# Attention outputs transposed and projected earlier in each slot, and the first half's state scan laid out anew

**Profiler page.** The page is one execution under the profiler, slowest core; times in us unless marked ns, Lnnn a source line. Parts: engine busy times, 40 slices in busy tenths (PEclk is TensorE's granted clock), DMA queues, the critical chain, the costliest instruction groups (busy, mean ns, idle before and its releaser), DMA issues.

```text
span 177.2 us, 3277 instructions; the slowest of 8 cores (174.4 to 177.2 us)
## 1 busy us (share of the span) xinstructions
PE 142.6 (80%) x917; PEld 126.4 (71%) x917; DVE 116.2 (66%) x225; ACT 74.5 (42%) x206; POOL 73.0 (41%) x82
## 2 busy tenths in 40 slices
PE   5837999899999999999979888686899606873623
PEld 5727989888989999999969786676888505542411
DVE  1175456686384494765443899935497999999541
ACT  2142178757566545453455938015106783000010
POOL 4055064804003000001389999923374992590000
PEclk9965699999999999999999999788559975678555
DMA  3999999000000000000177000000059000000000
GB/s 86 227 293 323 292 311 222 19 0 4 0 0 4 0 4 4 0 0 6 43 234 201 0 6 2 0 0 4 4 203 264 9 0 0 2 0 0 0 0 15
DMA packets 6990, 12.31 MB, mean 69 GB/s; under 512 B 1117, under 2 KB 4094, under 8 KB 6846
## 3 DMA queue, kind: packets, MB, share of 16 engines
q1 hardware_dynamic: 6974, 12.12, 24.1%
HBM read 12.01 MB, written 0.10 MB: 68 GB/s over the span
## 4 chain that ended last, share of the span: by engine, by line
PE 50%; DVE 17%; issue 16%; ACT 6%; DMA 4%; SPq 3%; POOL 1%; DVEq 1%; ACTq 0%; POOLq 0%
PE bank L1235 10%; DVE state L1022 6%; PE bank L1218 5%; PE bank L1237 5%; DMA decay<-wq 4%; PE bank L1199 3%; PE bank L1284 3%; PE bank L1202 3%; PE bank L1208 3%; PE bank L1205 3%; PE bank L1209 3%; PE bank L1267 2%; PE bank L1270 1%; PE bank L1182 1%; ACT decay L768 1%
## 5 line engine op out<-in xcount | busy, mean ns | idle before, releaser
L1235 PE MATMUL bank<-rows,ptH 128*128 128x386 f32 (+1 forms) x104 | 35.3, 391 | 2.7 <-DVE ptL L914 2.0
L1322 PE MATMUL bank<-decay,ident 128*128 128x256 f32 x56 | 20.4, 517 | 9.8 <-DVE decay L1027 7.7
L903 DVE TENSOR_REDUCE cmax<-bank 128x1 f32<-128x384 f32 (+2 forms) x32 | 18.2, 568 | 14.0 <-PE bank L1209 13.8
L1237 PE MATMUL bank<-rows,ptL 128*128 128x194 f32 (+1 forms) x104 | 27.0, 259 | 0.0
L1022 DVE TENSOR_TENSOR_SCAN state<-decay,state 128x528 f32<-128x528 f32 x16 | 26.8, 1709 | 0.0
L914 DVE TENSOR_TENSOR ptL<-bank,ptH 128x384 fp32r<-128x384 f32 (+1 forms) x32 | 18.7, 586 | 10.3 <-ACT ptH L712 10.2
L712 ACT ACTIVATE ptH<-bank 128x384 fp32r<-128x384 f32 (+1 forms) x32 | 16.4, 520 | 21.1 <-PE bank L1218 20.9
L1322 PEld LDWEIGHTS bank<-decay,ident 128*128 128x128 f32 x56 | 13.7, 263 | 13.3 <-issue 11.5
L1235 PEld LDWEIGHTS bank<-rows,ptH 128*128 128x128 f32 (+1 forms) x104 | 20.5, 197 | 3.1 <-issue 3.1
L1237 PEld LDWEIGHTS bank<-rows,ptL 128*128 128x128 f32 (+1 forms) x104 | 20.9, 201 | 0.0
L704 ACT ACTIVATE prob<-bank,nmax 128x384 f32<-128x384 f32 (+2 forms) x32 | 17.3, 592 | 2.1 <-DVE nmax L907 2.0
(11 more groups left out here) (217 smaller groups left out, 281.4 us busy)
## 6 DMA issues: line engine op xcount, KB each, us to landing
bcr<-bc_scratch SPq DMA_DIRECT2D x4, 512.0 KB, 7.8
ct<-bc_scratch SPq DMA_DIRECT2D x4, 512.0 KB, 7.0
decay<-wq SPq DMA_DIRECT2D x4, 256.0 KB, 7.7
decay<-wk SPq DMA_DIRECT2D x4, 256.0 KB, 8.1
wo_s<-wo SPq DMA_DIRECT2D x1, 1024.0 KB, 9.7
state<-ctxT SPq DMA_DIRECT2D x4, 192.0 KB, 6.5
bcr<-ctx SPq DMA_DIRECT2D x2, 288.0 KB, 9.2
state<-ctxT SPq DMA_DIRECT2D x2, 256.0 KB, 5.8
```

What stands on the lines that cost most here:

```text
L903: ins = dve.tensor_reduce(cmax[:, t % 2, c:c + 1], bank[c][:, 0:n], AX.X, ALU.max)
L1235: pe.matmul(o_of(t)[:, 0:RW], ptH[i % PT_BUFS][0:m, k, :], rows[0:m, k0 + k, :], start=k0 + k == 0, stop=False)
L1237: last = pe.matmul(o_of(t)[:, 0:RH], ptL[i % PT_BUFS][0:m, k, :], rows[0:m, k0 + k, 0:RH], start=False, stop=k0 + k == KT - 1)
L1322: last = pe.matmul(red_ps[p][h], ident[:], dA[p][:, h, s0:s0 + per, 1:], start=i == half[0] and s0 == s.start, stop=i == half[-1] and s0 + ...
```

**Old kernel.**

| what | value |
|---|---|
| time, median of 3 runs | 179.29 us (179.03 to 179.91) |
| the profiled execution's own time | 179.06 us |
| its span on the slowest core | 177.2 us |
| TensorE matmul busy | 142.6 us (80%) |
| VectorE busy | 116.2 us (66%) |
| ScalarE busy | 74.5 us (42%) |
| GpSimd busy | 73.0 us (41%) |
| slots 4 and 5 (59.3 to 80.9 us) | 10.8 us each, TensorE busy throughout, granted clock 1.00 |
| slots 6 and 7 (80.9 to 108.0 us) | 13.6 and 13.5 us, TensorE busy 12.59 and 11.94 us, clock 1.00 |
| 108 to 125 us | TensorE busy 12.78 us, VectorE 11.33 us, clock 0.82 |
| 125 to 143 us | TensorE busy 14.64 us, VectorE 14.96 us, GpSimd 11.59 us, clock 0.78 |
| 143 to 165 us | VectorE busy 21.71 us, TensorE 11.95 us, GpSimd 11.25 us, clock 0.58 |
| 165 us to the end | 12.2 us, clock 0.50 |

**Reference program.**

```python
x = x + cross_attention(layernorm(x), ctx)      # 16 heads of 64, softmax over 1601 keys, then @ Wo + bo
x = x + selective_scan(layernorm(x))            # below
x = x + mx_fp6_linear(layernorm(x))             # 256 x 256, both sides rounded to blocks of FP6

def selective_scan(x):                          # 64 tokens, one chunk, 256 channels, 64 states
    xn = rmsnorm(x) * norm_w
    delta_lo, Bs, Cs = split(xn @ x_proj_w.T)
    dt = softplus(delta_lo @ dt_proj_w.T + dt_proj_b)
    for each token:                             # h: [256, 64]
        h = exp(dt * A) * h + dt * B * xn       # "decay" * h + "u"
        y = sum over states of h * C            # "gate", then "reduce"
    return (y + x * D) @ out_proj_w.T
```

**Modification.** In a slot, TensorE now transposes `osb` of tile t-2 right behind the scores of step 2 (before: at the end of step 2), applies the value projection at the end of step 2 (before: step 3) and the output projection right behind the scores of step 3 (before: later in step 3). VectorE normalizes with two of the three operations ahead of the maximum of step 1 and the third ahead of the low half, and adds the projected output ahead of the low half of step 3. ScalarE copies the transposed output a step earlier.

The stages of part 0 start one step earlier (step 23, not 24). All its `u` are made by GpSimd (before: two of eight by VectorE). Its decays lie earlier, its scans later: two before step 38, two in step 38, the others in steps 39, 40, 41 and 43, where the first stages of part 1 are too (before: the last four in steps 39 and 40). Its last four gates on GpSimd come in step 49, behind GpSimd's `dta` and `u` of part 1 (before: steps 36 to 39). Its reductions on TensorE are in steps 48 and 50 (before: 41), and its `bank` and `y` in step 54, behind those of part 1 (before: 47 and 48). In one step the operations of part 1 come first.

```diff
--- before.py
+++ after.py
@@ -80,13 +80,13 @@
 def stages_of(p):
     if p < LAST:
         at = {"project": [0], "rsqrt": [0], "rs": [1], "dt_bias": [1], "softplus": [2], "dt": [2],
-              "dta": [3, 3, 3, 3, 4, 5, 6, 7], "dtx": [3],
-              "u": [4, 6, 3, 4, 5, 6, 7, 8],
-              "decay": [4, 4, 6, 6, 6, 11, 11, 11],
-              "scan": [6, 7, 7, 9, 15, 15, 16, 16],
-              "gate": [11, 11, 11, 11, 12, 13, 14, 15],
-              "reduce": [17, 17, 17, 17, 17, 17, 17, 17],
-              "bank": [23, 23], "y": [24]}
+              "dta": [3, 3, 3, 3, 4, 4, 4, 4], "dtx": [3],
+              "u": [5, 5, 5, 5, 6, 6, 7, 8],
+              "decay": [5, 5, 6, 6, 7, 7, 7, 7],
+              "scan": [8, 10, 15, 15, 16, 17, 18, 20],
+              "gate": [8, 11, 15, 16, 26, 26, 26, 26],
+              "reduce": [25, 25, 25, 25, 27, 27, 27, 27],
+              "bank": [31, 31], "y": [31]}
     else:
         at = {"project": [0], "rsqrt": [0], "rs": [1], "dt_bias": [2], "softplus": [2], "dt": [3], "rows": [3],
               "dta": [4, 4, 5, 6, 7, 8, 0, 0], "dtx": [4],
@@ -99,7 +99,7 @@
     return [(f"{name} {i}", step) for name, steps in at.items() for i, step in enumerate(steps)]
 
 
-TIMETABLE = sorted((4 * (LAST_TILE[p] + 3) + at, -p, k, *name.split())
+TIMETABLE = sorted((4 * (LAST_TILE[p] + 3) - (p < LAST) + at, -p, k, *name.split())
                    for p in range(NP) for k, (name, at) in enumerate(stages_of(p)))
 LAST_STEP = TIMETABLE[-1][0]
 
@@ -125,7 +125,7 @@
         t, c = step // 4, step % 4
         if 0 <= t - 2 < TILES - 1 and c == (2 if t < TILES else 3):
             turns.append(("o", t - 2))
-        if 0 <= t - 2 < TILES - 1 and c == 3:
+        if 0 <= t - 2 < TILES - 1 and c == (2 if t < TILES else 3):
             turns.append(("ao", t - 2))
         if 0 <= t - 2 < TILES - 2 and c == 3:
             turns.append(("out", t - 2))
@@ -159,7 +159,7 @@
 
 
 def u_on_dve(p, i):
-    return i < 6 if p == LAST else i < 2
+    return p == LAST and i < 6
 
 
 def gate_on_dve(p, i):
@@ -800,16 +800,17 @@
                     if t == TILES and c == 2:
                         high_of_group(t - 1, 2)
                         high_of_group(t - 1, 3)
-                    if 0 <= t - 2 < TILES and c == 3:
+                    if 0 <= t - 2 < TILES and c == (2 if t < TILES else 3):
                         copy_oT(t - 2)
-                        copy_ao(t - 2)
                     if 1 <= t <= TILES and (t < TILES or c < 2):
                         high_of_group(t - 1, c)
+                    if 0 <= t - 2 < TILES and c == (2 if t < TILES else 3):
+                        copy_ao(t - 2)
+                    if t < TILES and c == 3:
+                        exp_of_chunk(t, 0)
 
                     for p, name, i in at_step(step):
                         tail(p, name, i)
-                    if t < TILES and c == 3:
-                        exp_of_chunk(t, 0)
 
                     if t == 0 and c == 0:
                         qprime_high(EARLY_Q)
@@ -918,6 +919,7 @@
 
                 o = oraw if t < TILES - 1 else o_of(t)
                 if k == 0:
+                    wait(dve, s_o, t)
                     if t < TILES - 1:
                         dve.wait_ge(s_oraw, t + 1)
                     else:
@@ -1091,30 +1093,28 @@
                     if t < TILES:
                         if 0 <= t - 2 and c == 1:
                             normalize_o(t - 2, 0)
+                            normalize_o(t - 2, 1)
                         chunk_max(t, c)
-                        if 0 <= t - 2 and c == 1:
-                            normalize_o(t - 2, 1)
-                        if 1 <= t:
-                            low_of_group(t - 1, c)
                         if 0 <= t - 2 and c == 1:
                             normalize_o(t - 2, 2)
                         if 0 <= t - 2 and c == 3:
                             add_out(t - 2)
+                        if 1 <= t:
+                            low_of_group(t - 1, c)
                     if t == TILES and c == 0:
                         low_of_group(t - 1, 0)
-                        normalize_o(t - 2, 0)
-                        normalize_o(t - 2, 1)
                         low_of_group(t - 1, 1)
-                        normalize_o(t - 2, 2)
                     if t == TILES and c == 1:
                         low_of_group(t - 1, 2)
                         low_of_group(t - 1, 3)
+                        for k in range(3):
+                            normalize_o(t - 2, k)
                     if t == TILES + 1 and c == 2:
                         for k in range(3):
                             normalize_o(t - 2, k)
+                    if t == TILES + 1 and c == 3:
                         add_out(t - 3)
-                    if t == TILES + 2 and c == 0:
-                        add_out(t - 3)
+                        add_out(t - 2)
 
                     if t == 0 and c == NG - 1:
                         qprime_low(EARLY_Q)
@@ -1360,8 +1360,10 @@
 
                     if t < TILES:
                         scores(t, c)
+                    if 0 <= t - 2 < TILES - 2 and c == 2:
+                        transpose_o(t - 2)
                     if 0 <= t - 2 < TILES - 2 and c == 3:
-                        project_v(t - 2)
+                        project_out(t - 2)
                     if t == 1 and c == 0:
                         pe.wait_ge(s_qdA, QGROUPS)
                         pe.wait_ge(s_qdD, QGROUPS)
@@ -1376,14 +1378,11 @@
                             transpose_group(t - 1, g)
                     if 1 <= t < TILES and c == 2:
                         pv_group(t - 1, 0)
+                    if 0 <= t - 2 < TILES - 2 and c == 2:
+                        project_v(t - 2)
                     if 1 <= t < TILES and c == 3:
                         pv_group(t - 1, 1)
-                    if 0 <= t - 2 < TILES - 2 and c == 3:
-                        project_out(t - 2)
-                    if 1 <= t < TILES and c == 3:
                         pv_group(t - 1, 2)
-                    if 0 <= t - 2 < TILES - 2 and c == 2:
-                        transpose_o(t - 2)
                     if t == TILES and c == 1:
                         pv_group(t - 1, 0)
                         pv_group(t - 1, 1)
```

**Effect.** The kernel now needs 5.2% more time.

The changed kernel takes 188.89 us (187.65 to 189.64), the kernel before 179.32 us: a ratio of 1.052 with an interval of 1.046 to 1.059, so it is slower by 9.6 us (the difference of the medians). In the profiled execution the cores took 181.3 to 186.8 us (before: 174.4 to 177.2), and the granted clock ranged from 0.816 on the slowest core to 0.862.

A forecast was written before the change was run, and what follows sets the result against it. The prediction took TensorE to bound the slots up to tile 7 and VectorE the stage behind 143 us. Its terms summed to about +1.5 us, giving 180.8 us, with a range of 176 to 185.5.

The forecast's parts named there:

- the wait in slots 6 and 7: In slots 6 and 7, TensorE's wait for `osb` at the transpose replaces others of the same size: +0.3 us.
- the end of the loop: With one scan instead of two there, TensorE's 1.94 us idle for `ptL` and its slow matmuls go: about -3.3 us.
- part 1: Behind the last projection: late gates +1.5 us, late reductions +1, late `bank` and `y` +0.5, three scans about 0.
- slots 2 to 5: A transpose right behind step 2's scores leaves TensorE idle 0.6 to 0.7 us per slot: about +2.7 us.
- the copy: Three decays that delayed the copy of the last transposed outputs are done earlier: -1.2 us.
- the late gates: Four GpSimd gates, some 6 us, run while VectorE works through part 1 and slow it: +1.5 us.
- the late reductions: 32 reductions of part 0 queue on TensorE ahead of part 1's; they fit at 0.23 us each, not 0.46: +1 us.
- the late bank: Part 0's late `bank` and `y` cost +0.5 us.
- The three scans on the way: Behind the last projection, three scans instead of two share the chain, but GpSimd's gates no longer slow it: about 0.
- The other side: Strongest way to a faster kernel: `osb` comes early enough for the transposes, only the loop-end gains stand, 176.5 us; faster 0.38.

**Why the prediction was wrong.**

The direction was right, the size was not: a slowdown of 1.5 us was forecast, with a range up to 185.5 us, and 188.89 us was measured, 9.6 us more than before. The main cause is the place of the output's transposes. TensorE reaches them in slots 2 to 7 before the normalized output that they read (`osb`), or the bank that they write, is ready, and it stands there. With transposes that read data which was already there, and all else as in the changed kernel, the time went from 1.052 of the kernel before to 1.000 of it (180.44 against 180.46 us), although the waits for the bank stayed. The new order of a slot alone made the kernel slower by 4.8%.

Added up on the slowest core of the profiled executions, the terms missed by 8 us: the wait in slots 6 and 7 and the end of the loop by 4.0 us (forecast -3.0 together, measured +1.0), part 1 by 1.5, slots 2 to 5 by 1.3, the copy by 0.3, and 1.5 us was a later start of slot 2 on that core, which no term had; the end behind part 1 was 0.5 us shorter.

**A wait of 0.6 to 0.7 us in each of the slots 2 to 5, 2.7 us in all.** The mechanism was right and the sum too small. In slots 4 and 5 the wait for `osb` was 0.74 us and cost about 0.95 us a slot. Slots 2 and 3 grew by 1.4 and 0.7 us, where the transposes waited 1.51 and 0.58 us for something else that was not looked at: the bank they write was still being read by ScalarE. The four slots cost 4.0 us.

**In slots 6 and 7 the wait would replace others of the same size, +0.3 us.** This is the step that failed, in slot 7. Slot 6, without part 0's projection, got 0.5 us shorter. But in slot 7 a wait of 1.19 us for `osb` became one of 2.24 us. A transpose right behind the scores waits for as long as `osb` lags behind them, and the trace before showed that lag: 0.75 us in slot 5, from which the forecast took its wait, and 2.4 us in slot 7. There VectorE's two normalizing operations took 1.17 and 0.96 us beside GpSimd, not 0.31 and 0.41 as in slot 5, where GpSimd rests. The change put a row of eight `u` of 10.0 us on GpSimd beside them, and they took 1.08 and 0.94 us. The Trainium skill has a rule for this in "SBUF — State Buffer", section "SBUF: two separate sides": GpSimd and VectorE share a pair of ports, and when a VectorE operation needs that pair (in a two-port mode, or with two inputs from SBUF beside a GpSimd operation that reads SBUF), whichever of the two starts first holds it for its whole instruction and the other is blocked. The traces agree in two places: the maximum between these two operations, which reads one bank, took its usual 0.54 us, and `dta` of part 1 took 0.69 us where it started just ahead of a row of GpSimd operations and 1.47 us where such a row was running. On one core of another run VectorE was blocked for longer than one operation of GpSimd, as told at the end, and that goes beyond the rule.

**The end of the loop gains 3.3 us, since the wait for the low halves and the low clock behind it go.** The wait of 1.94 us did go. The low clock did not: it moved. Behind the wait of 2.24 us in slot 7 the granted clock fell to 0.50, the lower of TensorE's two levels (1.2 of 2.4 GHz), on six of the eight cores. On core 2 it stayed at 1.00, and the stretch from slot 7 to the transpose of tile 6 took 19.8 us, 3.1 us less than before, as forecast. On core 4 it stayed at 0.50 until 117 us, and the same stretch took 24.5 us. The time is that of the slowest of eight cores, so it counts the core where the fall lasts longest: 4.7 us between these two cores. With transposes of data that was already there TensorE waited only 1.2 to 1.3 us in slot 7, for the bank; the clock was 1.00 up to 116 us on all eight cores and the stretch took 19.0 us. That a wait in one place can bring the low clock into another, and that the slowest core counts it, was missing in the forecast.

**The copy of the last transposed outputs comes 1.2 us earlier.** About right on the slowest core: from the transpose of tile 6 to part 1's projection it took 6.9 instead of 7.8 us. On five other cores it took 7.2 to 7.6 us.

**Part 1 costs 3 us: 1.5 by the late gates, 1 by the late reductions, 0.5 by the late bank.** The stretch from its projection to that of `y` took 39.7 us before, and after it 44.2 us on the slowest core and 45.0 in the median, so 4.5 to 5.3 us more. The three scans on the way cost about nothing, as forecast: `dt` came 1.7 us earlier, and the scan behind it and a `dta` of 1.47 instead of 0.69 us gave that back. The late gates cost 3.0 us, twice the forecast: a run with three of them moved ahead of part 1's `dta` brought VectorE's work in that window from 9.0 to 6.05 us, and lost 2.2 us of it to `dt`, which the gates slowed in its place. The reductions did fit at 0.22 us each and cost about 0.3 us. Bank and `y` of part 0 cost 1.0 us behind those of part 1. This is not what makes the kernel slow as a whole: the layout of the scan gains about as much in the loop. Alone it took 180.81 us against 180.46 in the one execution in which no core was held up; in the three others, of 191.4 to 192.0 us, one or two cores were some 11 us longer than the rest.

**The other side, that `osb` comes early enough and only the gains stand, at 176.5 us.** By the forecast's own terms, without the +2.7 and the +0.3, it would be 177.8 us. With the wait for `osb` taken out the kernel was at the time of the kernel before. That run still had the waits for the bank; without them it would be some 3 us faster, which is about 176 us on the chip of the forecast. This is an estimate from the 2.1 us that slots 2 and 3 were longer and the 1.2 us waited in slot 7, and no run shows it. If it holds, the gains were there, and the forecast gave the waits too little weight.

**What to carry to other kernels.**

Before an instruction is put earlier in an in-order engine, set the time at which the engine would reach it beside the time at which its input is ready, in each stage by itself: where the engine never idles, the whole difference is lost each time. Here the lag was 0.75 us in one slot and 2.4 us in another, and both stood in the trace before. Look at the place that the instruction writes as well as at what it reads: a bank that another engine still reads holds it up just the same. Take durations from the stage where the instruction will run, with what the neighbour that shares its ports does there. A wait can also cost more behind it than itself, when the clock falls, and on several cores the worst of them is the time.

**What the runs showed of the hardware.**

With the new layout of the scan alone, one VectorE operation that otherwise takes 1.40 us in that place took 8.69 us on one core: it started 1.3 us after the first of eight back-to-back GpSimd operations of 1.2 to 1.3 us each, about where the first ended, and itself ended as their row ended. On the seven other cores of that execution the same operation, at the same point of the row, got through after 1.40 us. So on that core VectorE was not let in between two GpSimd instructions but only behind the last. In two other executions cores were long by the same 11 us; there is no trace of these, so that the cause was the same there is likely and not shown. Whether a break in GpSimd's row would prevent it was not tried.

A wait of 2.24 us on TensorE in the same place was followed by a fall of the granted clock on core 4 for some 10 us, on core 0 for a few (0.66 in the 4 us from 104 us on), and not before 120 us on cores 2 and 6 of the same execution. The stretch to the transpose of tile 6 took 24.5, 21.4 and 19.8 us. With the new order of a slot alone TensorE waited 2.4 us there, and the clock fell behind that wait on two of the eight cores; on the other six it stayed at 1.00 to 118 us and fell behind the next long wait, of 1.9 us. After waits of 1.2 to 1.3 us in this place (transposes of data that was already there) it fell on none of the eight cores up to 116 us, nor on the seven cores that waited 1.4 us (the layout of the scan alone). How long a wait may be without a fall can't be read from these runs.
